# A chain of eight layers in one kernel: gate matmuls 128 columns wide, one zero matmul per step, and a reordered attention stage

## The chip, the cores and the metric

The kernel runs on one core of a Trainium2 chip. A core has a matrix engine (TensorE, PE in the profile; its weight loads are listed apart as PEld), a vector engine (VectorE, DVE), an activation engine (ScalarE, ACT), GpSimd (POOL) and DMA queues. Each has its own instruction stream, and they meet at semaphores. The metric is the device time of one execution in microseconds; lower is better.

## The reference

The input `x` is (16, 512, 128) in float32: 16 batches of 512 tokens with 128 features. Eight layers follow one another, each applied to a layer norm of `x` and added to `x`: a graph convolution, a mixture of experts, a graph attention, a second mixture, a diffusion, an LSTM with attention over its prefix and suffix, a set of short window LSTMs, and an attention block that holds a third mixture. Two of them matter here. The LSTM layer is

```python
gates = xp + h @ W_hh.T                      # xp = x W_ih.T + b_ih + b_hh
i, f, g, o = jnp.split(gates, 4, axis=-1)
c = sigmoid(f) * c + sigmoid(i) * tanh(g)
h = sigmoid(o) * tanh(c)                     # 512 steps, one after another
w = argmax(logits) * h; inc = cumsum(w)
return 2.0 * h + (inc - w) * fw_att + (inc[:, -1:] - inc) * bw_att
```

The last layer normalizes `x` again (rms norm on the layer norm's result), projects to four query and two key/value heads of 32, rotates queries and keys, takes causal softmax attention per batch, projects the result and adds it, and passes the sum through the third mixture.

## The kernel before

`X` stays in SBUF for the whole kernel as [128 tokens, 16 batches, 4 tiles, 128 features]. Each layer is a stage with its own blocks of instructions for each engine, and a barrier ends it. A matmul of float32 operands runs as two passes, each with its own weight load, so the trace counts two instructions for each.

**The LSTM stage** (`lstm`). The state is held transposed: 128 hidden units on the partitions and 16 batches as columns, so one step writes 16 columns. A chunk is 16 steps. PSUM holds two chunks of gates: banks `IF`, `GB` and `OB` have 256 columns (16 steps of 16 batches) for each gate. Ahead of its use, a chunk gets the input part through 16 `piece` matmuls, one per step of the chunk before: the even ones add the bias (`b_sum`, one row, times `ones`), the odd ones W_ih times the normalized input. Step t then does the following.

- PE (L1469, `gate_step`): the four matmuls of W_hh with the state, in the order i, f, g, o. The moving operand is a window into `hz`, a row of zeros with the 16 state columns in it, and `WIDE` says how many columns the window has: 128 for i, 64 for f, 16 for g and 128 for o. The columns beyond the 16 add zero. Then come an optional transpose of a normalized input tile (every sixth step up to step 287), one `piece`, logits of the chunk before in steps 1 to 4, and `fill` (L1477): up to `FILLERS` = 3 matmuls on an all-zero operand, one fewer in a step that had a transpose or logits. The last chunk has neither pieces nor fills.
- ACT: sigmoid of i and f (L1555) when f is done, tanh of g (L1558) when g is done, a copy of the last state into `seq`, sigmoid of o (L1562), tanh of the cell (L1564).
- DVE: products (L1664), the cell (L1667), the new state into `hz` (L1669), whose semaphore `h_done` starts PE's next step. Behind it DVE does side work: layer norm units and, in odd steps, the prefix sums.

Ahead of the loop four groups of inputs are normalized and transposed, and the 16 pieces of chunk 0 run after the last of them. After the loop the result is turned back: for each batch one matmul (L1532) spreads the suffix row over all 512 columns of a bank and four matmuls with the identity (L1535) add the four transposed tiles of `seq`; DVE adds twice the bank to `X` (L1684).

**The attention stage** (`attention`). Batches are pipelined: `main(b, q, nxt, prev)` handles the four query tiles u = 0 to 3 of batch b, prepares batch `nxt` and finishes batch `prev`. Per tile PE computes scores of four heads into four banks (L2031), DVE masks and takes the maximum (`mask`, L2206, `peak`, L2212), ACT takes the exponential (L2131), PE transposes the probabilities (`turn`, L2038), ACT copies them (L2140), and PE applies them to the values (`attend`, L2051). One bank, `PJ`, serves everything else in turn: the transposes of the normalized input `h` (`turn_h`, L2003, copied by ACT at L2118), five projections (`project` 0 to 4: q, rotated q, k, rotated k, v; L2015 and L2019), each read by DVE's `rotate` (L2194), the transposed reciprocal sums of `prev` (`tail` 0, copied by ACT as `copy_sums`), and the output projection of `prev` (`tail` 1, L2066), added to `X1` by DVE (L2226). GpSimd takes the powers of the norms, adds the rotated halves to qF and kF (L2276), and adds `X1` to `X` (L2313). In `main`, `nxt` goes through its whole preparation: statistics in u = 0, `scale_h` (L2186), `turn_h` and its copy in u = 1, projections in u = 2 and 3. There is one buffer `h`.

**The third mixture** (`mixture` with tag m3) starts each batch with `tensor_copy` of `X` into an accumulator (L847), which the experts' results are added to.

Of the kernel before, what the change touches and what calls it, by code (L numbers as in the profile page):

```python
# [23 lines left out]
ALU = mybir.AluOpType  # L24
# [595 lines left out]
def mixture(nc, res, X, tag, w, hidden, act, rule, guard, router_bias, biases, adds_z,  # L620
# [12 lines left out]
    with Stage(nc) as ctx:  # L633
# [28 lines left out]
        with nc.Block() as block:  # L662
# [137 lines left out]
            def _(v):  # L800
# [34 lines left out]
                def main(b, q, nxt):  # L835
# [10 lines left out]
                    else:  # L846
                        v.tensor_copy(acc[:, :, :], X[:, b, :, :]).then_inc(acc_set.sem, 1)  # L847
# [543 lines left out]
FILLERS = 3  # L1391
WIDE = (P, 64, B, P)
LN_EVERY = 6


def lstm(nc, res, X):
# [5 lines left out]
    with Stage(nc) as ctx:  # L1402
# [14 lines left out]
        ones, zeros, b_sum = sb("ones", [1, PIECE * B]), sb("zeros", [P, P]), sb("b_sum", [1, 4 * D])  # L1417
# [17 lines left out]
        out_ready, x_done = sem("out_ready"), sem("x_done")  # L1435
# [4 lines left out]
        with nc.Block() as block:  # L1440
            @block.tensor
            def _(pe):
# [5 lines left out]
                def piece(c, n):  # L1448
# [40 lines left out]
                for k in range(T):  # L1489
                    pe.wait_ge(z_ready, k + 1)  # L1490
                    for i in range(T):
                        ins = pe.transpose(bank[k][:, i * P:(i + 1) * P], z0[k][:, i, :], res["ident"][:, :])
                    ins.then_inc(z_turned, 1)
                pe.wait_ge(started, 1)
                pe.wait_ge(const_set, 5)
                pe.wait_ge(seq_ready, T)
                for n in range(16):
                    piece(0, n)
                for t in range(N):
# [7 lines left out]
                    extra = 0  # L1507
                    if t % LN_EVERY == 5 and t // LN_EVERY < UNITS:
# [19 lines left out]
                for b in range(B):  # L1528
# [3 lines left out]
                    pe.matmul(o, res["ident"][0:B, b:b + 1].broadcast_to([B, P]), lastT[:, :].unsqueeze(1).broadcast_to([B, T, D]),  # L1532
                              start=True, stop=False, skip_group_check=True)
                    for i in range(T):
                        ins = pe.matmul(o[:, i * P:(i + 1) * P], seq[:, i * P + 1:(i + 1) * P + 1, b],  # L1535
                                        res["ident"][:, :], start=False, stop=True, skip_group_check=True)
                    ins.then_inc(out_ready, 1)

            @block.scalar
            def _(a):  # L1540
# [5 lines left out]
                for k in range(T):  # L1546
                    a.wait_ge(z_turned, k + 1)
                    a.activation(seq[:, 1:P + 1, k * T:(k + 1) * T],
                                 bank[k].rearrange("p (b t) -> p t b", b=T), ACT.Copy)\
# [30 lines left out]
            def _(v):  # L1580
# [70 lines left out]
                v.tensor_tensor(b_sum[:, :], res["b_ih"][:, :], res["b_hh"][:, :], ALU.add).then_inc(started, 1)  # L1651
# [8 lines left out]
                v.wait_ge(const_set, 5)  # L1660
                for t in range(N):
# [27 lines left out]
            def _(g_):  # L1689
# [9 lines left out]
                g_.memset(zeros[:, :], 0.0).then_inc(const_set, 1)  # L1699
                g_.memset(keep[:, :, :], 1.0).then_inc(const_set, 1)  # L1700
                for k in range(T):
                    rsqrt(k, ves[k], mvs[k], rstds[k], T)
                g_.wait_ge(const_set, 3)
# [239 lines left out]
def attention(nc, res, X, X1):  # L1943
# [7 lines left out]
    with Stage(nc) as ctx:  # L1951
# [6 lines left out]
        h, rstd2 = sb("h", [P, T, D]), two_sb("rstd2", [P, T])  # L1958
# [26 lines left out]
        wo_ready, x1_ready, x_done = c("wo_ready"), c("x1_ready"), c("x_done")  # L1985

        def run(eng, front, main):

            front(0, 0)
            main(0, 0, (1, 1), None)  # L1990
            with eng.Fori(0, B // 2 - 1) as j:
                main(j * 2 + 1, 1, (j * 2 + 2, 0), (j * 2, 0))
                main(j * 2 + 2, 0, (j * 2 + 3, 1), (j * 2 + 1, 1))
            main(B - 1, 1, None, (B - 2, 0))
            main(None, None, None, (B - 1, 1))

        with nc.Block() as block:
            @block.tensor
            def _(pe):
                def turn_h(b, q):  # L2000
                    pe.wait_ge(h_ready.sem, h_ready.done(b))
                    for t in range(T):
                        ins = pe.transpose(PJ[:, t * P:(t + 1) * P], h[:, t, :], res["ident"][:, :])  # L2003
# [66 lines left out]
                def front(b, q):  # L2070
                    turn_h(b, q)
                    for k in range(5):
                        project(b, q, k)
                    scores(b, q, 0)

                def main(b, q, nxt, prev):
                    for u in range(U):
                        if prev and u == 1:
                            tail(*prev, 1)
# [13 lines left out]
                        if prev and u == 0:  # L2093
                            if b is not None:
                                pe.wait_ge(v_copied.sem, v_copied.done(b))
                            tail(*prev, 0)
# [12 lines left out]
                        if b is not None:  # L2109
                            turn(b, q, u, 2)  # L2110
                            turn(b, q, u, 3)
                run(pe, front, main)

            @block.scalar
            def _(a):
# [32 lines left out]
                def front(b, q):  # L2148
                    copy_h(b, q)
                    copy_v(b, q)  # L2150

                def main(b, q, nxt, prev):
                    for u in range(U):
                        if b is None:
                            if u == 0:
# [3 lines left out]
                        exp(b, q, u, 1)  # L2159
                        exp(b, q, u, 2)  # L2160
# [3 lines left out]
                        if prev and u == 0:  # L2164
# [244 lines left out]
```

## Time and profile before

| | us |
|---|---|
| Median of 3 runs (5036.31 to 5039.08) | 5037.71 |
| The profiled execution: its own time | 5039.77 |
| Its span, first to last instruction | 5038.0 |
| PE busy in the span | 4649.9 (92%) |
| DVE busy | 2480.6 (49%) |
| ACT busy | 2023.6 (40%) |
| POOL busy | 327.0 (6%) |
| Mean granted TensorE clock | 0.957 of full |

Matmuls are pipelined and overlap in the records, so a busy PE isn't a PE at its peak. The granted clock is 1.00 (2.4 GHz) or 0.50 (1.2 GHz); a value between them is a mean over a stretch.

### The profile page before, as it was taken

How to read it: one execution, taken by the hardware profiler on the slowest of the kernel's cores; microseconds unless marked ns; L12 is line 12 of the kernel's file. 1: busy time of each engine (PE TensorE's matmuls, PEld its weight loads, DVE VectorE, ACT ScalarE, POOL GpSimd, SP SyncE). 2: the span in 40 equal slices, each digit the busy share in tenths (PEclk: the TensorE clock that was granted, in tenths of full speed). 3: DMA queues.
4: the chain of work that ended last, by engine and by line, in shares of the span. 5: the costliest groups of instructions: out<-in, count | busy, mean ns of one | idle time of the engine just before them, and what ended most of it. 6: DMA issues, size and time to landing. Idle time of an engine off the chain costs nothing. (4 is left out here: it accounts for less than half of the span.)

```text
span 5038.0 us, 84140 instructions
## 1 busy us (share of the span) xinstructions
PE 4649.9 (92%) x28955; PEld 3756.8 (75%) x28955; DVE 2480.6 (49%) x9070; ACT 2023.6 (40%) x5839; POOL 327.0 (6%) x523
## 2 busy tenths in 40 slices
PE   8899988889899989999999989999877769999999
PEld 5688865566677779999999966777544448888888
DVE  3355558677555543333333324444455545555555
ACT  1244434444333324444444414555455543333332
POOL 1000000111000000000000000000022210000000
PEclk9999999899999989999999959999888889999999
DMA  4000000000000000000000000000000000000000
GB/s 144 0 0 0 0 1 0 1 0 0 1 0 0 0 1 1 1 1 1 1 1 1 1 1 0 0 0 0 1 1 0 0 0 5 4 4 6 4 4 7
DMA packets 31622, 24.66 MB, mean 5 GB/s; under 512 B 4250, under 2 KB 28882, under 8 KB 30932
## 3 DMA queue, kind: packets, MB, share of 16 engines
q1 hardware_dynamic: 30052, 20.94, 1.4%
q8 instruction: 107, 1.75, 0.1%
q10 hardware_dynamic: 1392, 1.38, 0.1%
q14 instruction: 71, 0.58, 0.0%
HBM read 18.12 MB, written 4.19 MB: 4 GB/s over the span
## 5 line engine op out<-in xcount | busy, mean ns | idle before, releaser
L703 PEld LDWEIGHTS psum<-r_L_W,m_hF 128*128 128x128 f32 (+1 forms) x6144 | 762.3, 191 | 110.8 <-issue 46.7
L703 PE MATMUL psum<-r_L_W,m_hF 128*128 128x128 f32 (+1 forms) x6144 | 774.2, 276 | 12.3 <-ACT m_hF L764 12.3
L1469 PE MATMUL psum<-l_hz,r_W_hhT 128*128 128x128 f32 (+2 forms) x4096 | 579.8, 282 | 11.3 <-DVE l_hz L1669 8.8
L1469 PEld LDWEIGHTS psum<-l_hz,r_W_hhT 128*128 128x128 f32 x4096 | 507.9, 195 | 51.7 <-DVE l_hz L1669 22.2
L759 ACT ACTIVATE m_gate<-psum 128x512 f32<-128x512 f32 (+1 forms) x384 | 228.8, 596 | 598.6 <-PE psum L192 597.0
L861 DVE SCALAR_TENSOR_TENSOR m_acc<-psum,m_c,m_acc 128x128 f32<-128x128 f32 x1344 | 378.5, 344 | 177.6 <-PE psum L703 170.7
L808 DVE TENSOR_TENSOR m_hF<-psum,m_gate 128x512 f32<-128x512 f32 (+1 forms) x384 | 263.1, 689 | 390.0 <-ACT m_gate L759 386.2
L192 PE MATMUL psum<-m_z_high,m_W_high 128*128 128x512 f32 (+1 forms) x1024 | 436.9, 427 | 15.1 <-DVE m_W_low L830 15.1
L192 PE MATMUL psum<-m_z_high,m_W_low 128*128 128x512 f32 (+1 forms) x1024 | 404.4, 395 | 0.0
L192 PE MATMUL psum<-m_z_low,m_W_high 128*128 128x512 f32 (+1 forms) x1024 | 404.4, 395 | 0.0
L1477 PE MATMUL psum<-r_W_ihT,l_zeros 128*128 128x128 f32 x2664 | 398.7, 283 | 0.0
L764 ACT ACTIVATE m_hF<-psum,r_L_b 128x512 f32<-128x512 f32 x384 | 252.5, 686 | 337.1 <-PE psum L192 214.0
L1664 DVE TENSOR_TENSOR l_prods<-l_sig_if,l_gc 128x32 f32<-128x32 f32 x512 | 98.4, 192 | 538.3 <-ACT l_gc L1558 538.3
L1789 PE MATMUL psum<-w_hF,r_WihT 128*128 128x128 f32 (+3 forms) x1152 | 350.0, 413 | 7.1 <-DVE w_state L1913 5.0
L1477 PEld LDWEIGHTS psum<-r_W_ihT,l_zeros 128*128 128x128 f32 x2664 | 337.3, 192 | 22.9 <-issue 0.2
L1555 ACT ACTIVATE l_sig_if<-psum 128x32 f32<-128x32 f32 x512 | 100.9, 197 | 526.2 <-PE psum L1469 526.2
L1789 PEld LDWEIGHTS psum<-w_hF,r_WihT 128*128 128x128 f32 x1152 | 197.1, 192 | 51.3 <-issue 23.2
L192 PEld LDWEIGHTS psum<-m_z_low,m_W_high 128*128 128x128 f32 (+1 forms) x1024 | 184.4, 180 | 54.2 <-issue 0.2
L192 PEld LDWEIGHTS psum<-m_z_high,m_W_high 128*128 128x128 f32 (+1 forms) x1024 | 185.4, 181 | 51.5 <-issue 15.7
L192 PEld LDWEIGHTS psum<-m_z_high,m_W_low 128*128 128x128 f32 (+1 forms) x1024 | 185.6, 181 | 33.1 <-issue 0.2
L1246 PE MATMUL psum<-g_A_t_high,g_hT_high 128*128 128x512 f32 x512 | 203.3, 397 | 4.6 <-ACT g_hT_high L1288 4.5
L1248 PE MATMUL psum<-g_A_t_low,g_hT_high 128*128 128x512 f32 x512 | 202.5, 395 | 0.0
(288 smaller groups left out, 7628.0 us busy)
## 6 DMA issues: line engine op xcount, KB each, us to landing
r_X<-in_x SPq DMA_DIRECT2D x16, 256.0 KB, 4.3
out_x<-r_X SPq DMA_DIRECT2D x16, 256.0 KB, 2.2
r_L_W<-in_L_w1T SPq DMA_DIRECT2D x1, 1364.0 KB
r_L_W<-in_L_w3T SPq DMA_DIRECT2D x1, 1364.0 KB
r_adj_t<-in_adj_t ACTq DMA_DIRECT2D x1, 1024.0 KB, 6.2
r_L_W<-in_L_w2T SPq DMA_DIRECT2D x8, 128.0 KB
r_WihT<-in_WihT SPq DMA_DIRECT2D x1, 1024.0 KB
r_WhhT<-in_WhhT SPq DMA_DIRECT2D x1, 1024.0 KB
```

The source lines that it names most:

```text
L192: ins = pe.matmul(out, a, b, start=(start and n == 0), stop=(stop and n == 2))
L703: ins = pe.matmul(Y[e % 2][:, t * P:(t + 1) * P], hF[e % 2 * C + j][0:size, t * P:(t + 1) * P], w["W2"][0:size, e, j, :], start=(j == 0), ...
L759: a.activation(gate[n % 2][0:size, :], H[n % HS * 2][0:size, :], act)\
L764: a.activation(hF[n % HR][0:size, :], H[n % HS][0:size, :], act, bias=w["b1"][0:size, e, j:j + 1]).then_inc(hF_ready.sem, 1)
L808: v.tensor_tensor(hF[n % HR][0:size, :], H[n % HS * 2 + 1][0:size, :], gate[n % 2][0:size, :], ALU.mult).then_inc(hF_ready.sem, 1)
L861: ins = v.scalar_tensor_tensor(out=dst, in0=Y[e % 2][:, t * P:(t + 1) * P], scalar=ro.c[q][:, t, e:e + 1], in1=acc[:, t, :], op0=ALU.mult, ...
L1246: pe.matmul(R[q][:, :], hT_parts[q].high[:, m, :], A_t.high[:, m, :], start=False, stop=False)
L1248: pe.matmul(R[q][:, :], hT_parts[q].high[:, m, :], A_t.low[:, m, :], start=False, stop=False)
L1469: return pe.matmul(gate(par, n, c0, c0 + wide), res["W_hhT"][:, n * D:(n + 1) * D], hz[:, t % 2, h0:h0 + wide], start=False, stop=True, sk ...
L1477: pe.matmul(gate(c % 2, which, k * P, (k + 1) * P), zeros[:, :], res["W_ihT"][:, 0:P], start=False, stop=False, skip_group_check=True)
L1555: a.activation(sig_if[:, :, :], IF[par].rearrange("p (g n) -> p g n", g=2)[:, :, cols], ACT.Sigmoid)
L1789: ins = pe.matmul(o, res["WihT"][:, p - 1, wc], x, start=True, stop=(s == 0))
```

## The change

In the LSTM stage `WIDE` becomes 128 for all four gates and `FILLERS` becomes 1. The bias matmul gets 128 rows (row 0 holds the bias, the other rows zero). The transposes ahead of the loop go to the odd banks, so that the eight bias pieces of chunk 0 can be issued before the inputs are complete. Three of the four output tiles are turned back within the loop: in even steps 296 to 358 and 424 to 454 PE transposes one tile of one batch and DVE adds twice the result to `X`. After the loop one tile per batch is left beside the suffix row.

In the attention stage `h` gets a second buffer, and `main` gets a fourth batch, `after`, whose statistics, norm and `scale_h` run one turn ahead of `nxt`. `turn_h` moves to the head of u = 0, project 0 to the end of u = 0, project 1 to u = 1, projects 2 and 3 to u = 2, project 4 to the head of u = 3; both tails move one tile later. GpSimd no longer adds `X1` to `X`; the third mixture adds both when it sets its accumulator.

```diff
 (mixture, no biases)
-                        v.tensor_copy(acc[:, :, :], X[:, b, :, :]).then_inc(acc_set.sem, 1)
+                        v.tensor_tensor(acc[:, :, :], X[:, b, :, :], src[:, b, :, :], ALU.add)\
+                            .then_inc(acc_set.sem, 1)
 (lstm)
-FILLERS = 3
-WIDE = (P, 64, B, P)
+FILLERS = 1
+WIDE = (P, P, P, P)
+OUT_AT = 296
+LATE_AT = 424
...
-                        pe.matmul(o, b_sum[0:1, cols], ones[0:1, :], start=(k == 0 and which != 1),
+                        pe.matmul(o, b_sum[:, cols], ones[:, :], start=(k == 0 and which != 1),
...
-                pe.wait_ge(const_set, 5)
+                pe.wait_ge(const_set, 6)
+                for n in range(0, 16, 2):
+                    piece(0, n)
                 pe.wait_ge(seq_ready, T)
-                for n in range(16):
+                for n in range(1, 16, 2):
                     piece(0, n)
...
+                    if out_unit(t) is not None:
+                        i, b = out_unit(t)
+                        pe.wait_ge(sums, SUMS * 8 * (i + 1))
+                        pe.transpose(TR[:, P:2 * P],
+                                     seq[:, i * P + 1:(i + 1) * P + 1, b], res["ident"][:, :])\
+                            .then_inc(out_turned, 1)
+                        extra = 1
...
-                    for i in range(T):
-                        ins = pe.matmul(o[:, i * P:(i + 1) * P], seq[:, i * P + 1:(i + 1) * P + 1, b],
-                                        res["ident"][:, :], start=False, stop=True, skip_group_check=True)
-                    ins.then_inc(out_ready, 1)
+                    pe.matmul(o[:, (T - 1) * P:], seq[:, (T - 1) * P + 1:N + 1, b], res["ident"][:, :],
+                              start=False, stop=True, skip_group_check=True).then_inc(out_ready, 1)
...
+                    if out_unit(t) is not None:
+                        i, b = out_unit(t)
+                        outs += 1
+                        v.wait_ge(out_turned, outs)
+                        v.scalar_tensor_tensor(out=X[:, b, i, :], in0=TR[:, P:2 * P],
+                                               scalar=2.0, in1=X[:, b, i, :], op0=ALU.mult, op1=ALU.add)
 (attention, PE)
+                def main(b, q, nxt, after, prev):
                     for u in range(U):
+                        if nxt and u == 0:
+                            pe.wait_ge(v_copied.sem, v_copied.done(b))
+                            turn_h(*nxt)
                         if prev and u == 1:
+                            if nxt:
+                                pe.wait_ge(rotated.sem, rotated.done(nxt[0], 1))
...
+                            tail(*prev, 0)
+                        if prev and u == 2:
+                            if nxt:
+                                pe.wait_ge(rotated.sem, rotated.done(nxt[0], 2))
                             tail(*prev, 1)
-                        if nxt and u == 2:
-                            project(*nxt, 0)
                         if nxt and u == 3:
-                            project(*nxt, 3)
+                            project(*nxt, 4)
                         if b is not None and u + 1 < U:
                             scores(b, q, u + 1)
                         if nxt and u == 2:
-                            project(*nxt, 1)
-                        if nxt and u == 3:
-                            project(*nxt, 4)
+                            if prev:
+                                pe.wait_ge(x1_ready.sem, x1_ready.done(prev[0]))
+                            project(*nxt, 2)
                         if b is not None:
                             turn(b, q, u, 0)
                             turn(b, q, u, 1)
...
                         if nxt and u == 1:
                             if prev:
-                                pe.wait_ge(x1_ready.sem, x1_ready.done(prev[0]))
-                            turn_h(*nxt)
+                                pe.wait_ge(rsumsF_ready.sem, rsumsF_ready.done(prev[0]))
+                            project(*nxt, 1)
                         if nxt and u == 2:
-                            project(*nxt, 2)
+                            project(*nxt, 3)
...
+                        if nxt and u == 0:
+                            project(*nxt, 0)
 (attention, DVE)
                             mask(b, q, u + 1, (0, 1))
+                            if prev and u == 1:
+                                scale(prev[0])
+                            if prev and u == 2:
+                                tail(*prev)
                             if nxt and u == 2:
-                                rotate(*nxt, 0)
+                                rotate(*nxt, 2)
                             mask(b, q, u + 1, (2, 3))
                             peak(b, q, u + 1)
...
+                        if nxt and u == 0:
+                            rotate(*nxt, 0)
+                        if nxt and u == 1:
+                            rotate(*nxt, 1)
+                        if nxt and u == 2:
+                            rotate(*nxt, 3)
+                        if after and u == 1:
+                            fr.vector_stats(v, *after)
+                        if after and u == 2:
+                            apply(*after)
+                        if after and u == 3:
+                            scale_h(*after)
 (attention, GpSimd)
                     if nxt:
-                        front(*nxt)
-                    if prev:
-                        b0 = prev[0]
-                        g.wait_ge(x1_ready.sem, x1_ready.done(b0))
-                        g.tensor_tensor(X[:, b0, :, :], X[:, b0, :, :], X1[:, b0, :, :], ALU.add)\
-                            .then_inc(x_done.sem, 1)
+                        rotate(*nxt, 0)
+                    if after:
+                        front(*after)
                     if nxt:
-                        turn(*nxt)
+                        rotate(*nxt, 1)
```

## Rows read from the trace of the kernel before

**Rows 1.** Stretches (us): length, then busy us of PE, PEld, DVE, ACT, POOL; granted clock.
```profile
1874.00:2919.00 1045.00, 1040.59 (x7941) 943.54 (x7940) 381.06 (x1820) 457.09 (x2572) 35.06 (x96) 1.00 0.01 1
2919.00:2953.00 34.00, 26.27 (x109) 22.55 (x109) 9.17 (x45) 10.72 (x67) 0.00 (x0) 0.54 0.00 0
2953.00:3026.00 73.00, 67.02 (x169) 38.71 (x169) 15.24 (x25) 0.74 (x2) 0.00 (x0) 0.50 0.00 0
3605.00:4112.00 507.00, 357.15 (x2944) 212.97 (x2944) 254.72 (x947) 261.13 (x818) 123.56 (x162) 0.82 0.00 0
3657.00:4087.00 430.00, 307.87 (x2572) 186.02 (x2568) 224.15 (x826) 226.12 (x714) 107.41 (x140) 0.83 0.00 0
4140.00:5038.00 898.00, 893.40 (x5532) 769.18 (x5530) 493.96 (x1560) 288.41 (x456) 16.89 (x28) 1.00 0.02 5
```
**Rows 2.** Timeline of two LSTM steps: start, duration, engine, line, operation, count.
```profile
2200.09 0.94 PE L1477 MATMUL psum<-r_W_ihT,l_zeros 128*128 128x128 f32 x6
...
2200.37 0.18 DVE L1669 TENSOR_TENSOR l_hz<-l_sig_o,l_tanh_c 128x16 f32<-128x16 f32 x1 [0.28 <-ACT l_tanh_c L1564]
...
2200.86 1.06 PE L1469 MATMUL psum<-l_hz,r_W_hhT 128*128 128x128 f32 x8
...
2202.54 0.18 DVE L1669 TENSOR_TENSOR l_hz<-l_sig_o,l_tanh_c 128x16 f32<-128x16 f32 x1 [0.28 <-ACT l_tanh_c L1564]
...
2203.47 0.20 ACT L1555 ACTIVATE l_sig_if<-psum 128x32 f32<-128x32 f32 x1 [0.69 <-PE psum L1469]
2203.65 0.18 ACT L1558 ACTIVATE l_gc<-psum 128x16 f32<-128x16 f32 x1
...
2204.55 0.18 DVE L1669 TENSOR_TENSOR l_hz<-l_sig_o,l_tanh_c 128x16 f32<-128x16 f32 x1 [0.28 <-ACT l_tanh_c L1564]
```
**Rows 3.** Timeline: first piece of chunk 0, and the first step's gates.
```profile
1862.45 0.50 PEld L1455 LDWEIGHTS psum<-l_ones,l_b_sum 1*128 1x128 f32 x2 [1.15 <-DVE l_bw_half L1658]
...
1873.68 1.83 PEld L1469 LDWEIGHTS psum<-l_hz,r_W_hhT 128*128 128x128 f32 x8
```
**Rows 4.** Timeline: the new state in two steps of the last chunk.
```profile
2936.47 0.17 DVE L1669 TENSOR_TENSOR l_hz<-l_sig_o,l_tanh_c 128x16 f32<-128x16 f32 x1 [0.32 <-ACT l_tanh_c L1564]
...
2939.13 0.18 DVE L1669 TENSOR_TENSOR l_hz<-l_sig_o,l_tanh_c 128x16 f32<-128x16 f32 x1 [0.32 <-ACT l_tanh_c L1564]
```
**Rows 5.** Timeline: one batch of the turning back after the loop.
```profile
2963.85 2.07 PE L1532 MATMUL psum<-l_lastT,r_ident 16*128 16x512 f32 x2
...
2965.85 1.81 PEld L1535 LDWEIGHTS psum<-r_ident,l_seq 128*128 128x128 f32 x8 [1.50 <-issue]
...
2967.89 2.07 PE L1532 MATMUL psum<-l_lastT,r_ident 16*128 16x512 f32 x2
```
**Rows 6.** Timeline: the reciprocal of `finish` in the attention's turns 1 and 15.
```profile
3656.01 0.25 DVE L2217 RECIPROCAL a_rtotal<-a_total 128x16 f32<-128x16 f32 x1
...
4086.91 0.26 DVE L2217 RECIPROCAL a_rtotal<-a_total 128x16 f32<-128x16 f32 x1
```
**Rows 7.** Timeline within one turn of the attention stage, all engines.
```profile
3804.66 1.02 PE L2015 MATMUL psum<-front_zF,r_wkrT 128*128 128x512 f32 x2
...
3820.17 1.87 DVE L2186 TENSOR_SCALAR a_h<-r_X,a_rstd 128x128 f32 x4
3820.45 1.31 POOL L2313 TENSOR_TENSOR r_X<-r_X  x1 [2.12 <-DVE r_X L2226]
...
3822.10 1.12 PE L2003 MATMUL psum<-r_ident,a_h 128*128 128x128 f32 x4 [4.30 <-DVE a_h L2186]
...
3826.47 1.14 PE L2031 MATMUL psum<-a_kF,a_qF 32*128 32x512 f32 x8
...
3827.81 0.69 DVE L2206 CUSTOM_DVE_ANT_0 a_prob<-psum,r_tri 128x512 f32<-128x512 f32 x1 [5.76 <-PE psum L2031]
...
3829.78 2.08 PE L2015 MATMUL psum<-front_zF,r_wqrT 128*128 128x512 f32 x2 [2.17 <-DVE a_rot_a L2194]
```
**Rows 8.** One line of the third mixture: durations in ns, minimum, median, maximum.
```profile
L847 DVE COPY m_acc<-r_X x16: 412/427/430, 4139.4 to 4984.3; 128x512 f32 x14, 128x512 f32<-128x512 f32 x2
```

More of the change, by code:

```diff
@@ L1984, in attention @@
         rsumsF_ready, y_scaled = c("rsumsF_ready"), c("y_scaled", credit=1)
-        wo_ready, x1_ready, x_done = c("wo_ready"), c("x1_ready"), c("x_done")
+        wo_ready, x1_ready = c("wo_ready"), c("x1_ready")
         def run(eng, front, main):
[L1989 to L1995, printed above, removed]
+            front()
+            main(0, 0, (1, 1), (2, 0), None)
+            with eng.Fori(0, B // 2 - 2) as j:
+                main(j * 2 + 1, 1, (j * 2 + 2, 0), (j * 2 + 3, 1), (j * 2, 0))
+                main(j * 2 + 2, 0, (j * 2 + 3, 1), (j * 2 + 4, 0), (j * 2 + 1, 1))
+            main(B - 3, 1, (B - 2, 0), (B - 1, 1), (B - 4, 0))
+            main(B - 2, 0, (B - 1, 1), None, (B - 3, 1))
+            main(B - 1, 1, None, None, (B - 2, 0))
+            main(None, None, None, None, (B - 1, 1))
         with nc.Block() as block:
@@ L2146, in copy_sums, with front, main @@
                     a.activation(rsumsF[:, :], PJ[:, :], ACT.Copy).then_inc(rsumsF_ready.sem, 1)
[L2148 to L2152, printed above, removed]
+                def front():
+                    copy_h(0, 0)
+                    copy_v(0, 0)
+                def main(b, q, nxt, after, prev):
                     for u in range(U):
                         if b is None:
-                            if u == 0:
+                            if u == 1:
                                 copy_sums(prev[0])
@@ L2159, in main @@
                         exp(b, q, u, 1)
+                        if nxt and u == 0:
+                            copy_h(*nxt)
+                        if prev and u == 1:
+                            copy_sums(prev[0])
+                        if nxt and u == 3:
+                            copy_v(*nxt)
                         exp(b, q, u, 2)
@@ L2227, in tail, with front, main @@
                                     X1[:, b, :, :], ALU.add).then_inc(x1_ready.sem, 1)
-                def front(b, q):
-                    fr.vector_stats(v, b, q)
-                    apply(b, q)
-                    scale_h(b, q)
-                    for k in range(4):
-                        rotate(b, q, k)
-                    mask(b, q, 0, range(HEADS))
-                    peak(b, q, 0)
-                def main(b, q, nxt, prev):
+                def front():
+                    fr.vector_stats(v, 0, 0)
+                    apply(0, 0)
+                    scale_h(0, 0)
+                    fr.vector_stats(v, 1, 1)
+                    apply(1, 1)
+                    for k in range(4):
+                        rotate(0, 0, k)
+                    scale_h(1, 1)
+                    mask(0, 0, 0, range(HEADS))
+                    peak(0, 0, 0)
+                def main(b, q, nxt, after, prev):
                     for u in range(U):
@@ L2241, in main @@
                             finish(*prev)
-                        if b is not None and u + 1 < U:
+                        if b is None:
+                            if u == 1:
+                                scale(prev[0])
+                            if u == 2:
+                                tail(*prev)
+                            continue
+                        if u + 1 < U:
                             mask(b, q, u + 1, (0, 1))
+                            if prev and u == 1:
+                                scale(prev[0])
+                            if prev and u == 2:
+                                tail(*prev)
                             if nxt and u == 2:
-                                rotate(*nxt, 0)
+                                rotate(*nxt, 2)
                             mask(b, q, u + 1, (2, 3))
                             peak(b, q, u + 1)
-                        if nxt and u == 0:
-                            fr.vector_stats(v, *nxt)
-                        if prev and u == 0:
-                            scale(prev[0])
-                        if nxt and u == 0:
-                            apply(*nxt)
-                        if prev and u == 1:
-                            tail(*prev)
-                        if nxt and u == 1:
-                            scale_h(*nxt)
-                        if nxt and u == 2:
-                            rotate(*nxt, 1)
-                        if nxt and u == 3:
-                            rotate(*nxt, 2)
-                            rotate(*nxt, 3)
+                        elif nxt:
                             mask(*nxt, 0, range(HEADS))
                             peak(*nxt, 0)
+                        if nxt and u == 0:
+                            rotate(*nxt, 0)
[9 more added lines that the diff above has]
+                            scale_h(*after)
                 run(v, front, main)
@@ L2292, in front @@
                         .then_inc(rstd2_ready.sem, 1)
-                def turn(b, q):
-                    rotate(b, q, 0)
-                    rotate(b, q, 1)
                 def spread(b):
@@ L2303, in spread, with main @@
                         .then_inc(rsums_ready.sem, 1)
-                def main(b, q, nxt, prev):
+                def main(b, q, nxt, after, prev):
                     if prev:
```

62 lines of the change are left out of this document (33 added, 29 removed).

## The prediction

> **What bounds the kernel now.** I read the page first: PE is busy 92% of the span, but its slices and the chain that ended last mix nine stages, so I went on to the table of stretches [rows 1]. There the reader sees which stages the change touches: the LSTM loop, whose PE is busy 1040.59 of 1045 us at full clock; the end of the loop and the turning back, at half clock; the attention stage, whose PE is busy 307.87 of 430 us in its 14 regular turns at a mean clock of 0.83, with no other engine above 226.12; and the third mixture, whose PE has no idle time.
>
> The loop needed the timeline [rows 2]. A step is a ring: new state (L1469's trigger, L1669), gate matmuls, sigmoid and tanh, cell, state. The state's starts are 2.17 and 2.01 us apart in turn; the mean is 2.09. In the long one PE is late: the state is ready at 2200.37 + 0.18 = 2200.55, but six filler passes that began at 2200.09 hold PE, and the gates start at 2200.86. In the short one PE waits for the state, and the ring itself is the bound.
>
> The attention stage needed the timeline too [rows 7]. After the maximum of tile 2, PE waits 4.30 us for `scale_h`, which itself stands behind `tail` and runs 1.87 us while GpSimd's addition runs beside it. ACT has nothing to do in that time, and the clock is at half speed afterwards: a projection of 512 columns takes 2.08 us instead of 1.02. From the first and the last reciprocal, 14 turns take 4086.91 - 3656.01 = 430.9 us, 30.8 each [rows 6].
>
> **The LSTM loop: fillers and widths.** A pass of PE comes every 0.112 us: eight gate passes take 1.06, of which the last, 0.28 long, gives (1.06 - 0.28)/7 [rows 2]. The eight are 128, 64, 16 and 128 columns wide and keep this pace whatever the width, so wider gates don't delay the passes behind them. They end later themselves. A column costs 0.83 ns: two passes of 512 columns take 1.02 us [rows 7], two of 128 columns 0.112 + 0.28 = 0.39, and the 768 columns between them 0.63. So f ends 64 x 0.83 = 0.053 us later and g 112 x 0.83 = 0.093 later. Is g on the ring? Its last pass starts two places behind f's (0.223) and is now 48 columns shorter (0.040), so it ends 0.18 after f, which is just when ACT is through with its sigmoid: tanh starts 0.18 behind [rows 2]. With both at 128 columns it ends 0.22 behind, and ACT waits for it. The ring therefore grows by between 0.053 (g hidden) and 0.093 (g exposed); I take 0.093, as g is on the edge already. The o gate keeps its width.
>
> One filler in place of three ends the lateness. A step then has eight gate passes, two of a piece and two of a filler (or logits, or a transpose or two): 12 x 0.112 = 1.34 us and at most 14, 1.57, well inside 2.1. Every step becomes a short one with wide gates, 2.01 + 0.09 = 2.10, against a mean of 2.09 now. In 31 chunks, 496 steps, that is +6 us (bounds: 2.06 gives -13; widening that costs nothing at all, 2.01, gives -40). In the last chunk, at half clock, steps are 2.66 us [rows 4], and g's 112 columns cost twice as much, 0.19: 16 steps, +3. Loop: +9.
>
> The 64 transposes in the loop fall on even steps, where DVE has no prefix sums, and after step 287, where no layer norm is left. DVE is busy 381 of 1045 us [rows 1], and its addition, of a length such as the projection of one tile needs, fits between the state and the next products. I cost them at nothing; were that cover gone, 64 additions of at most 0.69 (the price of four times as many columns) would be 44 us.
>
> **Around the loop.** The 16 pieces of chunk 0 take from 1862.45 to 1873.68, 0.70 us each, as a one-row matmul and a 128-row one alternate at half clock [rows 3]. Weight loads of equal height go at (1.81 - 0.31)/7 = 0.214 us a pass there [rows 5], so 32 passes take 6.9, and half of them start about 0.7 earlier: -5 us (-9 if the clock also rises earlier). After the loop a batch takes 2967.89 - 2963.85 = 4.04 us; six of its eight identity passes go, 6 x 0.214 = 1.3, for 16 batches -21 us [rows 5]. DVE's addition there is far shorter than a batch. LSTM in sum: 9 - 5 - 21 = -17.
>
> **The attention stage.** The preparation of `after` runs a turn ahead, so the wait of 4.30 us goes, and so does GpSimd's addition beside `scale_h`. What is late next? I walked one new turn along ACT, whose own work is 226.12/14 = 16.2 us [rows 1, 6], and added the waits that the new order gives it.
>
> - In u = 2 PE does the output projection (8 passes, 0.9), scores of tile 3, and then waits for `x1_ready` with `project` 2, all turns of tile 2 and so ACT's copies behind it. From scores to mask are 3827.81 - 3826.47 = 1.34; two masks and `tail`, each an operation of DVE on 512 columns and put at 0.69 [rows 7], 2.0 as they overlap a little; `project` 0.86 until PE is free; a turn 0.6. In sum about 5.7 after the output projection begins, in which ACT has 1.1 us of exponentials left (an estimate): 4.6 to 4.8 idle.
> - In u = 1 the reciprocal sums wait for `project` 0 (1.02), `rotate` (0.69) and four transposes (about 0.6), of which ACT covers all but 1.0.
> - Smaller ones (the maximum of tile 2, `project` 3 ahead of the later turns, row changes): 2.2, an estimate from the same rows.
>
> That is 16.2 + 4.8 + 1.0 + 2.2 = 24.2 us a turn at full clock. DVE's sum, 224.15/14 = 16.0, and GpSimd's stay below it; GpSimd's kF now stands behind the power for `after`, about 2 us later than it could be, but ahead of ACT's need. PE still has an idle stretch of nearly 3 us at `x1_ready`, so the clock will sometimes fall: none of the projections at half speed leaves 24.2, all four (4 x 1.06) give 28.4; I take one, 25.2. Over 14 turns: 14 x (30.8 - 25.2) = -78. For the start of the stage and its first turn (51 us up to the first reciprocal) I take -5, about one turn's gain; the last GpSimd addition ends the stage 1.3 us earlier [rows 7]. Stage: -84 (from -98 at 24.2 to -35 at 28.4).
>
> **The third mixture.** The copy of 0.43 [rows 8] becomes an addition of 0.69 (DVE's price for 512 columns, [rows 7]): 16 x 0.26 = 4 us on DVE, which is idle 404 of 898 us while PE is full [rows 1]. It is hidden; 0, at most +4.
>
> **Sum.** -17 - 84 = -101 on a span of 5038.0. The profiled execution took 5039.77, 2.1 above the median of the three runs, 5037.71; set against the median, 5037.7 - 101 = 4937. Less than 0.2% (10 us) is about what a measurement of this kernel can't tell from no change.
>
> **Rivals.**
>
> *The attention gain is eaten by the new wait (0.15).* `x1_ready` now holds back projections and turns, and if the clock falls there in every turn the ring could close at 30 us again. For it speak the mean clock of 0.83 and PE's idle stretch; against it that the old wait was longer and stood in series with four projections. Only the LSTM's part would be left, about 5020.
>
> *The clock falls in the LSTM loop (0.06), the case on the slower side.* With two of three fillers gone, PE has 0.7 us idle in each step. In the last chunk, which has no pieces and no fillers, the granted clock is 0.54 over the stretch and the step 2.66 [rows 1, 4]. At half clock a wide step would be 2.85, 0.75 above 2.10. All 496 steps would add 372: 5309. It decides from 101/0.75 = 135 steps, about eight chunks. Against it: the gates, the piece and one filler stay in every step, and gate and bias matmuls get wider. The Trainium skill (TensorE: Matmul & The Clock Gate, Part 1) puts this as the default state being throttled and activity releasing the throttle; that rule speaks against taking fillers out. This trace agrees in the last chunk, which loses the clock without them.
>
> *More is gained than forecast (0.14).* If ACT's waits overlap better and a turn takes 20 us, the stage gives 73 more: 4864. If the wider gates cost nothing, the loop stays at 2.01: 4888. For it speaks that tanh of g now starts without a wait; against it, PE's order at `x1_ready`.
>
> *Nothing measurable changes (0.02).* Gains and losses cancel; it needs a partial clock loss.
>
> **How the numbers follow.** The forecast of 4937 with its own spread has 0.63. Faster by over 0.2%: 0.63 + 0.15 + 0.14 = 0.92; within: 0.02; slower: 0.06. The range reaches to the loop at 2.06 with 24.2 us turns and a little beyond below, 4880, and to turns of nearly 30 us above, 5000.
>
> **What would show it.** In the profile after: state starts 2.10 apart in every step, with PE waiting for the state; tanh of g waiting on PE; about 2.7 us per batch after the loop; first gates about 5 us earlier; attention turns near 25 us with the wait for `h` gone and PE idle ahead of `project` 2; granted clock still 1.00 in the loop. The prediction is wrong if the loop's clock falls, if a step is not 2.06 to 2.10, or if the turns stay above 29 us.

## The result, and where the time went

The median fell from 5038.4 us (5036.31 to 5039.23, 4 runs) to 4952.18 us (4948.52 to 4953.53, 4 runs), a ratio of 0.9828 [0.9811, 0.9845]. That is 86 us faster; the forecast was 101, in a range of 4880 to 5000. The profiled execution after has a span of 4951.2 us against 5038.0. Cut by the first instruction of each stage, the 86.8 us between the spans divide so:

| Part | before | after | change | forecast |
|---|---|---|---|---|
| all that runs before the LSTM stage | 1850.0 | 1848.1 | -1.9 | 0 |
| LSTM: to the first new state | 26.3 | 18.8 | -7.5 | -5 |
| LSTM: first to last new state | 1076.2 | 1079.7 | +3.5 | +9 |
| LSTM: from there to the window LSTMs | 73.6 | 52.8 | -20.8 | -21 |
| window LSTMs | 580.3 | 580.8 | +0.5 | 0 |
| attention | 505.3 | 423.6 | -81.7 | -84 |
| third mixture, to the end | 926.3 | 947.4 | +21.1 | 0 |

Six of the seven parts lie within 6 us of the forecast. The third mixture lost 21 us, about a quarter of what attention gained, and it was to lose nothing. These are the stretches of after that answer to [rows 1] (length, then busy us of PE, PEld, DVE, ACT, POOL, then granted clock; the last two columns, of the DMA queues, aren't used):

```profile
1870.00:2910.00 1040.00, 788.90 (x5894) 694.49 (x5892) 387.66 (x1856) 429.13 (x2557) 35.05 (x96) 1.00 0.00 1
2911.00:2947.00 36.00, 25.28 (x118) 21.68 (x117) 9.74 (x48) 12.63 (x72) 0.00 (x0) 0.64 0.00 1
3579.00:4004.00 425.00, 324.24 (x2944) 191.06 (x2944) 237.60 (x945) 259.11 (x818) 102.25 (x146) 0.93 0.00 1
3624.00:3978.00 354.00, 274.41 (x2572) 163.19 (x2572) 203.68 (x812) 224.49 (x713) 86.53 (x120) 0.97 0.00 0
4030.00:4948.00 918.00, 902.35 (x5537) 775.25 (x5535) 498.75 (x1562) 288.83 (x457) 16.88 (x28) 0.99 0.02 5
```

The loop keeps its clock of 1.00 with a quarter of PE's busy time gone. Attention's 14 regular turns take 354 us in place of 431, at a mean clock of 0.97 in place of 0.83: in six of the 14 the clock falls for 3.4 us, where before it fell twice in every turn. The mixture's PE, which had 4.6 us without work in 898, has 15.65 in 918, and its clock is no longer 1.00.

One LSTM step of after, beside [rows 2] (timeline: start, duration, engine, line, operation):

```profile
2202.85 0.18 DVE L1692 TENSOR_TENSOR l_hz<-l_sig_o,l_tanh_c 128x16 f32<-128x16 f32 x1 [0.28 <-ACT l_tanh_c L1586]
...
2203.09 1.16 PE L1483 MATMUL psum<-l_hz,r_W_hhT 128*128 128x128 f32 x8 [0.50 <-DVE l_hz L1692]
2203.83 0.20 ACT L1577 ACTIVATE l_sig_if<-psum 128x32 f32<-128x32 f32 x1 [1.01 <-PE psum L1483]
...
2204.06 0.18 ACT L1580 ACTIVATE l_gc<-psum 128x16 f32<-128x16 f32 x1
...
2204.95 0.18 DVE L1692 TENSOR_TENSOR l_hz<-l_sig_o,l_tanh_c 128x16 f32<-128x16 f32 x1 [0.28 <-ACT l_tanh_c L1586]
```

The states are 2.10 apart, here and in every step up to the fall of the clock in the last chunk; PE waits for the state, and tanh starts 0.23 behind the sigmoid, 0.05 later than before. After the loop a batch takes 2.74 us in place of 4.04 [rows 5]:

```profile
2959.40 2.07 PE L1555 MATMUL psum<-l_lastT,r_ident 16*128 16x512 f32 x2
2961.40 0.80 PE L1558 MATMUL psum<-r_ident,l_seq 128*128 128x128 f32 x2
2962.14 2.07 PE L1555 MATMUL psum<-l_lastT,r_ident 16*128 16x512 f32 x2
```

In attention, the two reciprocals that answer to [rows 6], and one turn's wait for `x1_ready` on PE, DVE and ACT:

```profile
3624.00 0.25 DVE L2257 RECIPROCAL a_rtotal<-a_total 128x16 f32<-128x16 f32 x1
...
3812.25 1.16 PE L2099 MATMUL psum<-r_woT,a_yF 128*128 128x128 f32 x8 [0.72 <-DVE a_rot_b L2234]
3813.34 1.14 PE L2064 MATMUL psum<-a_kF,a_qF 32*128 32x512 f32 x8
3816.64 1.12 PE L2048 MATMUL psum<-front_zF,r_wkT 128*128 128x512 f32 x2 [2.17 <-DVE r_X L2266]
...
3814.67 0.69 DVE L2246 CUSTOM_DVE_ANT_0 a_prob<-psum,r_tri 128x512 f32<-128x512 f32 x1 [1.18 <-PE psum L2064]
...
3815.90 0.69 DVE L2266 TENSOR_TENSOR r_X<-psum,r_X 128x512 f32 x1
...
3818.13 0.49 ACT L2180 ACTIVATE a_probT<-psum 128x384 f32<-128x384 f32 x1 [4.34 <-PE psum L2071]
...
3827.11 0.66 PE L2036 MATMUL psum<-r_ident,a_h 128*128 128x128 f32 x4 [0.56 <-DVE a_h L2226]
...
3977.93 0.25 DVE L2257 RECIPROCAL a_rtotal<-a_total 128x16 f32<-128x16 f32 x1
```

A turn takes (3977.93 - 3624.00)/14 = 25.28 us. The wait for `h` has shrunk from 4.30 us [rows 7] to 0.56, and the longest wait is now the one for `x1_ready`: 2.17 on PE, 4.34 on ACT.

Now the mixture. In the main loop of this stage one round is two batches. Here is DVE of after where one round ends and the next begins, and PE behind it:

```profile
4143.97 0.19 DVE L608 TENSOR_TENSOR m_c<-m_hot 128x32 f32<-128x32 f32 x1
...
4147.43 0.69 DVE L847 TENSOR_TENSOR m_acc<-r_X 128x512 f32 x1 [3.27 <-issue]
4148.04 1.28 DVE L808 TENSOR_TENSOR m_hF<-psum,m_gate 128x512 f32<-128x512 f32 x2
4148.78 0.15 PEld L192 LDWEIGHTS psum<-m_z_high,m_W_high 128*85 128x85 f32 x1 [2.59 <-DVE m_hF L808]
```

And the stretch behind it:

```profile
4150.00:4153.40 3.40, 3.40 (x15) 3.22 (x14) 0.73 (x2) 0.59 (x1) 0.00 (x0) 0.50 0.00 0
```

DVE does nothing for 3.27 us, and the releaser is "issue": no semaphore that the profile shows holds it. Its sequencer takes the loop's jump at 4144.06, and its next instruction comes 3.05 us behind the jump's end. ACT has had the gates of the next two chunks ready since 4144.28 and 4145.68, but their products stand behind L847. PE's loads wait 2.59 us for them, and then the granted clock is 0.50 for 3.4 us. Before, the same place reads so:

```profile
4365.30 0.19 DVE L608 TENSOR_TENSOR m_c<-m_hot 128x32 f32<-128x32 f32 x1
4365.90 0.43 DVE L847 COPY m_acc<-r_X 128x512 f32 x1 [0.41 <-issue]
```

The pause behind the jump is there 0.22 to 0.24 us in each of the six rounds; after it is 2.99 to 3.20, and behind four of the six pauses the clock falls. A round grew from 112.56 us ((4928.16 - 4252.82)/6, from jump to jump) to 116.24 ((4841.49 - 4144.06)/6), which is 22 us in all. And the DMA view of the loop shows traffic that wasn't there. Before, stretch 4260 to 4920 (queue, kind: packets, MB, share):

```profile
q1 hardware_dynamic: 5808, 2.88, 1.5%
```

After, stretch 4150 to 4836:

```profile
q1 hardware_dynamic: 5808, 2.88, 1.4%
q14 instruction: 28, 0.23, 0.1%
```

Before, DVE ran its loop without fetching an instruction; after, it fetches 8 KB blocks in every round, the first of them 1.3 us behind the jump. (That q14 is DVE's own queue follows from the experiments below: in whole executions PE's fillers change the instruction packets of q8, 89, 94 and 109 with none, one and three, and leave q14 at 103, while 58 more instructions on DVE take q14 to 74 and leave q8 at 94.)

### The profile page after: what moved, and what is told of

The parts are those of the page before. It is cut to its first block and busy times, and to the rows that moved or that the text cites. A ratio compares the mean times of both kernels' runs of the same rounds, so it can differ in the third digit from the quotient of the medians.

```text
span 4951.2 us, 79823 instructions
## 1 busy us (share of the span) xinstructions
PE 4347.2 (88%) x26851; PEld 3468.1 (70%) x26851; DVE 2476.8 (50%) x9118; ACT 1997.5 (40%) x5839; POOL 306.2 (6%) x508
## 5 line engine op out<-in xcount | busy, mean ns | idle before, releaser
L1483 PE MATMUL psum<-l_hz,r_W_hhT 128*128 128x128 f32 x4096 | 601.4, 290 | 262.6 <-DVE l_hz L1692 262.6
L1336 DVE TENSOR_TENSOR g_hF<-psum,g_dz 128x512 f32<-128x512 f32 x128 | 88.5, 692 | 224.3 <-PE psum L1255 224.3
L2246 DVE CUSTOM_DVE_ANT_0 a_prob<-psum,r_tri 128x128 f32<-128x128 f32 (+3 forms) x256 | 115.0, 488 | 123.1 <-PE psum L2064 113.2
```

Source lines behind the costliest of these rows:

```text
L1483: return pe.matmul(gate(par, n, c0, c0 + wide), res["W_hhT"][:, n * D:(n + 1) * D], hz[:, t % 2, h0:h0 + wide], start=False, stop=True, sk ...
L2246: v.tensor_tensor_reduce(prob[t % 2][:, hd, 0:w], S[hd][:, 0:w], res["tri"][:, N - w:N], 1.0, -3e38, ALU.add, ALU.max, top[q][:, at:at + 1])\
```

## Experiments

### Third mixture: the addition, or where DVE's code lies?

Two edits could have done it. The new addition (0.69 in place of 0.43 us) stands where DVE stalls. But the change also gave DVE more instructions ahead of the mixture, in the LSTM and in attention, so that the mixture's code lies elsewhere. The first experiment adds 58 memsets of one column where DVE waits for PE. Their tile, `pad`, belongs to the LSTM stage alone; for the mixture they only shift DVE's code:

```diff
                 for b in range(B):
+                    for k in range(b, 58, B):
+                        v.memset(pad[:, k:k + 1], 0.0)
                     v.wait_ge(out_ready, b + 1)
```

> The changed kernel with 58 memsets of one column on DVE in the LSTM's turning back, where DVE waits for PE; they compute nothing, and all of DVE's code behind them lies 58 instructions further on. Theory 'code placement' (DVE's jump back in the third mixture's loop fetches its code anew in each of 6 rounds): the pause behind the jump falls from 3.05 us to about 0.24, no instruction is fetched in the loop, the mixture takes 927 us in place of 947, the whole 4932. Rival 'the addition' (0.69 in place of 0.43 us ahead of the products): nothing changes, 4952. Rival 'the clock' (dips of 3.4 us that come by themselves): the dips stay where they are, 4952.

Measured: 4926.95 us (4926.13 to 4930.55, 4 runs), 25 less than after; ratio to before 0.9777 [0.9761, 0.9793]. The pause behind the jump is 0.26 to 0.27 in all rounds, and the mixture takes 925.2 us. Its DVE at such a jump:

```profile
4368.72 0.19 DVE L608 TENSOR_TENSOR m_c<-m_hot 128x32 f32<-128x32 f32 x1
4369.37 0.69 DVE L847 TENSOR_TENSOR m_acc<-r_X 128x512 f32 x1 [0.46 <-issue]
```

Its queues from 4260 to 4800, without instruction packets:

```profile
q1 hardware_dynamic: 4752, 2.36, 1.5%
```

And the stretch that answers to the mixture's in [rows 1]:

```profile
4030.00:4925.00 895.00, 894.17 (x5536) 769.86 (x5534) 497.99 (x1561) 289.63 (x456) 16.90 (x28) 1.00 0.02 5
```

The addition is still there at 0.69, and it costs nothing; the dips of the clock are gone too, so they followed the pause. The counter-test puts the same memsets into the kernel before:

> The kernel before with the same 58 memsets on DVE and nothing else of the change. Code placement: the pause behind DVE's jump back rises from 0.24 to about 3 us, instructions are fetched in the loop, the third mixture takes 943 to 947 us in place of 926, the whole 5055 to 5059. The addition, and the clock: no edit of theirs is here, so 5038.

Measured: 5058.51 us (5056.81 to 5061.27, 5 runs), 20 more than before; ratio 1.0038 [1.0024, 1.0053]. The pauses are 3.00 to 3.12, and the mixture takes 946.8 us. Its DVE at a jump:

```profile
4368.74 0.19 DVE L608 TENSOR_TENSOR m_c<-m_hot 128x32 f32<-128x32 f32 x1
4372.26 0.43 DVE L847 COPY m_acc<-r_X 128x512 f32 x1 [3.32 <-issue]
```

And among its queues from 4260 to 4800 the instruction packets appear:

```profile
q14 instruction: 22, 0.18, 0.1%
```

The third test takes the addition away, so that attention's result is left out of the sum, and leaves the code where it lay (`v.tensor_copy(acc, X)` in place of the addition at L847):

> The changed kernel with the copy in place of the addition in the third mixture; attention's result X1 is left out of the sum. Code placement: DVE's code lies where it lay, the pause of 3 us stays, the mixture takes 945 to 947 us. The addition: the mixture is back at 926 to 930 us.

Measured: one run of 4954.05 us; the mixture takes 947.3, the copy 0.43 with 3.19 to 3.31 us of "issue" ahead of it. So the loss is the code's place, shown from both sides, and the addition has no part in it. The Trainium skill (Runtime: NRT & Kernel Launch, Instruction fetch mechanics) says that an engine holds a small window of its program, refilled in sequence, and that a taken jump to a target outside the window waits for a fetch. The trace agrees with the wait, with 3.0 us for it. The block that this page of the Trainium skill gives is 16 KiB, while DVE's packets here are 0.23 MB / 28, about 8 KB, and the measurement decides.

Why 58 instructions are enough is read from the packets' times and not shown by a run: in after they come about 41, 173 and 295 instructions behind each jump, and a round has 350 that the trace records; so the round would touch four blocks of 8 KB, and after the shift three.

### Attention: what bounds the new turn?

In tile 2 of a turn DVE takes two masks of tile 3 ahead of the addition that gives `x1_ready`, though the addition's input is there first (PE's output projection comes before the scores). The edit exchanges them:

```diff
+                            if prev and u == 2:
+                                tail(*prev)
                             mask(b, q, u + 1, (0, 1))
                             if prev and u == 1:
                                 scale(prev[0])
-                            if prev and u == 2:
-                                tail(*prev)
```

> The changed kernel; in tile 2 of a turn DVE adds the output projection to X1 ahead of the first two masks of tile 3 and not behind them. Theory 'the wait for x1_ready bounds the turn': project 2 starts as soon as the scores are through, 2.1 us earlier; a turn falls from 25.3 to 23.2 us, 14 turns give 29, the whole 4923. Rival 'ACT gets it back later' (the masks come 0.7 later and so the maximum and the exponentials of tile 3): a turn of 24.6 or more, the whole 4942 to 4952.

Measured: 4914.32 us (4910.88 to 4915.99, 4 runs), ratio to before 0.9751 [0.9735, 0.9768], 38 less than after; the attention stage takes 388.6 us. PE and DVE of this kernel at the same place:

```profile
3815.26 1.14 PE L2064 MATMUL psum<-a_kF,a_qF 32*128 32x512 f32 x8
3816.33 1.12 PE L2048 MATMUL psum<-front_zF,r_wkT 128*128 128x512 f32 x2
...
3815.48 0.69 DVE L2266 TENSOR_TENSOR r_X<-psum,r_X 128x512 f32 x1
3816.60 0.69 DVE L2246 CUSTOM_DVE_ANT_0 a_prob<-psum,r_tri 128x512 f32<-128x512 f32 x1 [0.43 <-PE psum L2064]
```

Its reciprocals (ns, then first and last start; from first to last 336.1 us, in after 371.3):

```profile
L2257 DVE RECIPROCAL a_rtotal<-a_total x16: 244/248/254, 3620.4 to 3956.5; 128x16 f32<-128x16 f32 x16
```

And a stretch of its regular turns:

```profile
3620.00:3940.00 320.00, 264.00 (x2576) 158.95 (x2574) 203.75 (x814) 224.67 (x715) 86.57 (x121) 1.00 0.00 0
```

PE's wait is gone, and the masks start no later, since DVE had been idle 1.18 us ahead of them. A turn takes 22.8 us. The stage gained 35 us where 29 were expected; the clock is 1.00 through the turns where it was 0.97, which points to the rest, but no run separates the two.

### The LSTM loop: widths, fillers, bias height

Six kernels, each with one or two settings of after changed. Only constants differ, and in the last one the rows of the bias matmul.

`WIDE = (P, 64, B, P)`:

> The changed kernel with the gate widths of before (128, 64, 16, 128) and still one zero matmul a step. Theory 'f and g are on the ring': every step is as long as the short step of before, 2.01 in place of 2.10, the loop 1034 in place of 1080 us, the whole 4907. Rival 'the clock needs the wide gates': the granted clock falls to 0.5 in the loop, a step takes about 2.66 as in the last chunk of before, the whole 5220.

Measured: 4906.94 us (4906.2 to 4910.06, 4 runs), ratio to before 0.9744 [0.9727, 0.976], 45 less than after. The step is 2.008 up to the last chunk, the loop 1034.8, the clock 1.00 up to there. The wide gates cost 0.092 a step, and here they bought nothing.

`WIDE = (P, P, B, P)`, g alone narrow:

> The changed kernel with g alone back at 16 columns (128, 128, 16, 128). The prediction's term for f alone: a step of 2.06 (2.01 + 0.053), tanh starting right behind the sigmoid. Rival 'a width costs nothing, the order of passes does': 2.10 as with all four wide, or 2.01.

Measured: 2.008, not 2.06; one run of 4905.56. With f wide the sigmoid starts later, but tanh does not:

```profile
2201.00 1.16 PE L1483 MATMUL psum<-l_hz,r_W_hhT 128*128 128x128 f32 x8 [0.40 <-DVE l_hz L1692]
...
2201.75 0.20 ACT L1577 ACTIVATE l_sig_if<-psum 128x32 f32<-128x32 f32 x1 [0.65 <-PE psum L1483]
2201.88 0.18 ACT L1580 ACTIVATE l_gc<-psum 128x16 f32<-128x16 f32 x1
```

Tanh starts 0.88 behind the first gate pass, with f at 64 columns as with f at 128: it waits for g alone, whose last pass starts 0.579 behind the first in both. So f's width is free, and the whole 0.092 is g's. Most of it is a later start: in after, with g wide, g's last pass starts 0.660 behind the first gate pass. Its two passes then start 0.112 apart; with 16 columns they are 0.031 apart here. The passes don't keep one pace whatever their width.

`FILLERS = 3`, all gates wide:

> The changed kernel with three zero matmuls a step again. Theory 'PE late by its fillers': steps alternate, 2.10 where there are none in the way and about 2.17 where six passes of fillers hold PE (lateness 0.32 less the 0.09 by which the ring is longer), mean 2.13 to 2.14, the loop 16 to 20 us longer. Rival 'the ring hides them now': 2.10 throughout.

Measured: 2.10 in every step up to the last chunk, mean 2.101; one run of 4949.7. The expectation from the fillers was wrong. `FILLERS = 3` with the narrow gates, the loop of before but for the height of the bias matmul (and, late in the loop, the transposes), settles why:

> The changed kernel with the widths of before and three zero matmuls: the loop of before but for the bias passes, which stay 128 rows high, and the transposes of the turning back. Theory 'the third and second filler made PE late', as predicted: steps of 2.01 and 2.17 in turn, mean 2.09. Rival 'the one-row bias pass made PE late' (it holds the pass behind it by 0.2 us): 2.01 throughout, the whole 4907.

Measured: 2.00 to 2.01 in every step up to the last chunk, mean 2.007, none of 2.17; one run of 4904.66. The first two lines are PE of before behind the gates of one step, the last two PE of this kernel at the same place:

```profile
2203.86 0.48 PE L1455 MATMUL psum<-l_ones,l_b_sum 1*128 1x128 f32 x2
2204.27 0.94 PE L1477 MATMUL psum<-r_W_ihT,l_zeros 128*128 128x128 f32 x6
```

```profile
2201.32 0.39 PE L1469 MATMUL psum<-l_ones,l_b_sum 128*128 128x128 f32 x2
2201.54 0.83 PE L1491 MATMUL psum<-r_W_ihT,l_zeros 128*128 128x128 f32 x6
```

The one-row bias pair keeps the next pass away for 0.41 us, the 128-row pair for 0.22; the bias pair starts 1.09 behind the first gate pass in before and 1.00 here; and six filler passes take 0.94 behind a one-row pair, 0.83 here. Together that is 0.39, more than the 0.26 by which the gates of a long step of before start late (0.49 behind the state's start, in a short step 0.23). So behind a bias pass of full height six filler passes do no harm. That fewer fillers would have cured it without the full height is likely: in bias1, below, with a one-row bias, one filler and wide gates, the last filler pass starts 0.38 ahead of the gates, where passes come every 0.11, which leaves 0.27 to spare, and narrow gates would take 0.092 of that. No run has narrow gates, one filler and a one-row bias.

`FILLERS = 0`, all gates wide, tests the clock:

> The changed kernel with no zero matmul at all. If the wide gates and the pieces alone keep the clock, steps stay at 2.10 and the whole at 4952. If the one zero matmul keeps it, the granted clock falls in the loop, a step takes 2.7 to 2.85, and the whole 5240 to 5320.

Measured: 2.10, one run of 4955.45, and a clock of 1.00 up to the last chunk with PE busy 688 of 990 us:

```profile
1870.00:2860.00 990.00, 687.56 (x5042) 597.62 (x5040) 370.36 (x1776) 409.09 (x2436) 35.11 (x96) 1.00 0.00 1
```

The bias matmul one row high again, in the new order (`b_sum[0:1, cols], ones[0:1, :]`):

> The changed kernel with the bias matmuls one row high again, their order kept. In the loop one filler leaves PE room, so 2.10 by either theory. Before the loop: if the height of the bias pass paid the 7.5 us of the prologue, they come back; if the order of the pieces did, the prologue stays at 18 to 20 us in place of 26.

Measured: the prologue takes 20.5 us (after 18.8, the other kernels of that order 18.2 to 19.8, before 26.3), the loop stays at 2.10; one run of 4950.89. By this run the order pays 5.8 of the 7.5 us; what the height adds is hardly more than the spread of the others:

```profile
1857.70 3.77 PE L1469 MATMUL psum<-l_ones,l_b_sum 1*128 1x128 f32 x16
1861.40 3.41 PE L1473 MATMUL psum<-l_seq,r_W_ihT 128*128 128x128 f32 x16
```

Sixteen one-row passes in a row come every 0.21 us at half clock, as 128-row passes do; in before, where the heights alternated, 32 passes took 11.2 us, 0.35 each [rows 3]. It is the change from one height to the other that costs: at full clock, in a step of before, 0.19 for each change.

### The three that paid, together

> The changed kernel with the three edits that paid by themselves: gate widths of before (-45), the addition of the output projection ahead of the masks (-38), and the 58 memsets (-25). If they are independent, as stages that follow one another should be: 4952 - 108 = 4844. If DVE's code placement or the granted clock couples them, 4865 or more.

Measured: 4848.27 us (4842.61 to 4849.47, 4 runs), ratio to before 0.9624 [0.9608, 0.964]; 104 below the changed kernel and 190 below the one before. The loop is at 2.007, a turn at 22.8, the pause behind the jump at 0.26 to 0.27. The 4844 of independent parts lies within the four runs, so the parts don't disturb one another.

## Why the prediction was right, and where it was wrong

- **Third mixture, the step that failed.** "It is hidden; 0, at most +4" was true of the addition and false of the stage: +21.1, more than the whole miss of 15 us. The price asked what the new operation does and not what the change does to the code behind it. The profile of before had the number that mattered, a pause of 0.24 behind the jump with no instruction packets; it couldn't say how far that was from 3 us.
- **Loop step.** Forecast 2.10, measured 2.100; the price of 0.093 for g's columns is 0.092. The way there was in part wrong. The passes don't "keep this pace whatever the width": g's last pass starts 0.660 behind the first with wide gates and 0.579 with g narrow, so 0.08 of the 0.092 is a delay that the prediction had ruled out; that its columns times 0.83 ns give the same price is luck. The lower bound of 2.06 (f on the ring, g hidden) doesn't exist: f is free. And "One filler in place of three ends the lateness" names a cure that wasn't needed: the 128-row bias, which the prediction priced ahead of the loop alone, ends it with three fillers too. Even steps had won 40 us of the loop (480 steps of 2.09 to 2.007), and the widening spent them. Over the whole loop +3.5 for +9: the bulk gave 480 x 0.0103 = +4.9, the first steps -2.2, since the clock was up by then, and the last chunk +0.7 for the +3: its steps at half clock take 2.82 in place of 2.66, near the price, but fewer of them were at half clock.
- **Ahead of the loop.** -5 forecast, -7.5 measured, and -9.7 with the first steps, near the -9 that the text gave for a clock that rises earlier. It does: 0.50 ends at 1863.0, 15 us into the stage, and in before at 1880.8, 31 us into it. The named cause, equal heights next to each other, holds: bias1 gets most of it from the order alone.
- **Turning back.** 16 batches at 2.74 for about 2.7: -20.8 for -21. The transposes in the loop cost nothing, as costed: step 2.100 where they run and where they don't. There are 48 of them and not 64, so the bound of 44 us should have been 33.
- **Attention.** A turn of 25.28 for 25.2; ACT's wait at `x1_ready` 4.34 for 4.6 to 4.8, the one for the reciprocal sums 1.0 to 1.5 for 1.0. That the sum fits so closely is in part luck: the eight turns without a fall of the clock take 24.95 on average, more than the 24.2, and the other six 25.7, while the forecast had put a projection at half speed into every turn. The stage's start gave 5.8 for 5; its end lost 1.1 where 1.3 were to be gained. By the prediction's own terms the slow end of the stage's range is -40 and not -35. The rival in which the new wait eats the gain stayed away, but the wait is real: without it the stage is 35 us shorter.
- **The clock.** It doesn't fall in the loop ahead of the last chunk, not even with no filler (wide_f0); so missing fillers aren't enough to explain the fall in the last chunk, which has no pieces either. It did fall where the prediction hadn't looked, in the mixture behind four of the six pauses.

## What to carry to other kernels

Where a stage that was hardly touched changes its time, look at the idle time put down to "issue" at its loop's start and at the instruction packets, and shift the code by a few dozen instructions before blaming the edit: here that was worth 20 to 25 us either way. Price the parts of a bundled change one by one: the wider gates cost 45 us and hid that even steps had just won 40. On an engine that works in order, as DVE does in these traces, put first the operation whose input arrives first: moving the addition ahead of the masks gave 38 us.

## What the runs showed of the hardware that was not expected

- DVE's jump back costs 0.24 us or 3.0, with the same 350 recorded instructions in the round, depending on where the loop lies.
- A PE wait of 2.3 to 2.6 us in a stretch that is otherwise full was followed by 3.4 us at half clock in four of the six rounds of after.
- A change between 1-row and 128-row passes costs 0.2 us at full clock. Passes of one height don't pay it: at half clock sixteen one-row passes in a row come every 0.21 us, as 128-row passes do.
- The granted clock stays at 1.00 in the loop with PE busy 69% of the time (wide_f0, up to the last chunk).
